# A decoder layer on one core: every engine's steps in an order written out tile by tile, in place of one repeated interleaving

## The chip, the cores and the metric

The kernel runs on one core of one Trainium2 chip. The core's engines are TensorE (PE, matmuls and transposes), VectorE (DVE), ScalarE (ACT), GpSimd (POOL) and SyncE (SP, which here only issues DMAs). Each has its own instruction stream, executes it in order, and meets the others through semaphores alone. The metric is the device time of one execution in microseconds.

## The reference

One decoder layer on x of shape (2, 512, 128), in float32, with a layer norm behind each of its three parts:

```
x = layernorm(x + linear_attention(x))     # relu(q), relu(k), 16 heads of 8, causal prefix sums of k v^T
x = layernorm(x + cross_attention(x, ctx)) # own layer norms, 16 heads of 64, softmax over 77 keys
x = layernorm(x + moe(x))                  # 8 experts, the best 2 per token, and a shared expert, silu(g) * u
```

The linear attention multiplies phi(q) with the running sum over the tokens of phi(k) v^T and divides by a scale times the position. In the last part every expert is computed for every token: up projection 128 to 384, silu of one half times the other, weighted by the token's share of the expert (zero for all but two), down projection 192 to 128.

## The kernel before, in words

The 1024 tokens are eight tiles of 128, four for each batch entry. A tile passes three stages:

- **Linear attention** (`qkv`, `phi_qk`, `keep_v`, `outer`, `outer_round`, `outer_rest`, `prefix`, `weighted_prefix`, `sum_d`, `turn_q`, `keep_q`, `earlier_tiles`, `update_state`, `add_earlier`, `over_denominator`, `turn_o`, `keep_o`, `proj`, `norm1`, `rsqrt1`). The products phi(k) v are formed on POOL in two halves (L402), split into a high and a low float32r part (ACT L551, POOL L407), and summed over the tokens before by a matmul with a triangular matrix (`prefix`, L777). DVE multiplies with phi(q) (L1070), sums (L1076), adds the earlier tiles (L1082) and divides (L1086).
- **Cross-attention** (`scale_z`, `turn_z`, `xn_full`, `xn_round`, `xn_rest`, `scores`, `maximum`, `exps`, `invert`, `normalise`, `turn_probs`, `keep_probs`, `attend`, `norm2`, `rsqrt2`, `scale_x2`). The weights are folded with the context into G (for the scores) and VW (for the output) in 23 groups `prepare(0)` to `prepare(22)` before the first tile needs them; each goes through one of four PSUM banks in turn (c0, c1, c2, y), and ACT or DVE copies it out (`prep_copy`), so group g waits for the copy of group g-4. `attend` waits for all of them.
- **Experts** (`turn_x2`, `x2_full`, `x2_round`, `x2_rest`, `logits`, `rank_experts`, `experts_above`, `choose_experts`, `up`, `tanh`, `gate_g`, `hidden`, `turn_hidden`, `keep_hidden`, `down`, `norm3`, `rsqrt3`, `result`). up(t, e) writes bank c[e % 3]; tanh (ACT), gate_g and hidden (DVE) read it; turn_hidden(t, p) transposes the experts 2p and 2p+1 into bank c[2p % 3], and keep_hidden (ACT) copies that to SBUF for down(t, p), which sums in bank y. So up(t, 3) waits for the copy behind turn_hidden(t, 0), and so on: three banks carry a chain of up, tanh, gate, hidden, transpose, copy, up.

Before anything, PE multiplies the identity with itself eleven times (`keep_clock`), and once more in front of some `prepare` groups. DVE works out the decay (`decay_abs`, `decay_log`, `decay_scale`: 23 small instructions, each waiting for the one before) for `over_denominator`.

The order of the work is written by hand for each engine, in a function `step(i)`: a list of pieces, of which `at(lag, piece)` runs piece for tile i - lag and `once(n, piece)` runs only in step n. `steps` calls it for every i from below 0 to past the last tile, so one interleaving comes back in all of them, with the tiles at its ends left out. For instance PE's step i holds qkv of tile i, the scores of tile i-1, attend and the experts 0 to 5 of tile i-2, and the rest of the experts of tile i-3:

```python
at(0, qkv)
at(2, attend, False)
at(2, attend, True)
at(3, turn_hidden, 2)
```

SP first issues the loads of the inputs and weights, and then, in a list of its own, for each tile the load of the next xT (which waits for `qkv` of an earlier one) and the store of a finished tile (which waits for `result`).

Of the kernel before, what the change touches and what calls it, by code (L numbers as in the profile page):

```python
# [30 lines left out]
TILES = B * T // P  # L31
# [40 lines left out]


def turns(i):


    def at(lag, piece, *args):
        t = i - lag
        if 0 <= t < TILES:
            piece(t, *args)  # L80

    def once(step, piece, *args):
        if i == step:
            piece(*args)
    return at, once


def steps(step, first, lag):


    for i in range(first, TILES + lag):
        step(i)


def decoder_layer(nc, x, xT, first, ctx, decay, k, q, wv, wo, wup, wdown, out):
    with ExitStack() as stack:
# [243 lines left out]
        def _(pool):  # L340
# [133 lines left out]
            def step(i):  # L474
                at, once = turns(i)
                at(0, outer, 0)
                at(0, outer, 1)
                at(2, rsqrt2)
                at(1, xn_rest)
                at(0, outer_rest, 0)  # L480
                at(2, x2_rest)
                once(1, wup_rest, 4)
                at(2, experts_above)
                once(-2, rsqrt_context)
                at(0, outer_rest, 1)
                once(0, wup_rest, 0)
                once(0, wup_rest, 1)
                once(2, wup_rest, 6)
                once(2, wup_rest, 7)
                once(0, wup_rest, 2)  # L490
                once(-3, first_constants)
                once(1, wup_rest, 5)
                at(1, normalise, 0)
                at(1, normalise, 1)
                at(1, normalise, 2)
                once(-1, more_constants)
                at(0, update_state)
                at(3, rsqrt3)
                once(2, wup_rest, 8)
                once(0, wup_rest, 3)  # L500
                at(0, rsqrt1)

            steps(step, -3, 3)

        @block.scalar
        def _(act):
# [115 lines left out]

            def step(i):
                at, once = turns(i)
                at(0, keep_v)
                once(0, prep_copy, 6)
                at(3, tanh, 5)
                at(0, outer_round, 0)
                at(3, keep_hidden, 2)
                at(1, xn_full)  # L630
                at(1, xn_round)
                once(-1, prep_copy, 4)
                once(0, round_causal)
                at(3, tanh, 6)
                once(1, prep_copy, 14)
                at(3, tanh, 7)
                at(2, x2_full)
                at(2, x2_round)
                at(0, keep_q)
                once(1, prep_copy, 16)  # L640
                once(2, wup_round, 7)
                at(3, tanh, 8)
                once(0, prep_copy, 7)
                once(-4, keep_context)
                at(0, outer_round, 1)
                at(3, keep_hidden, 3)
                at(2, exp_logits)
                once(0, wup_round, 0)
                at(1, exps, 0)
                at(2, tanh, 0)  # L650
                once(0, wup_round, 1)
                once(-2, prep_copy, 2)
                once(0, prep_copy, 8)
                at(2, tanh, 1)
                at(3, keep_hidden, 4)
                once(0, wup_round, 2)
                at(1, exps, 1)
                once(0, prep_copy, 9)
                at(2, tanh, 2)
                at(2, keep_hidden, 0)  # L660
                once(0, prep_copy, 10)
                once(-3, prep_copy, 0)
# [23 lines left out]
        def _(pe):  # L686
# [214 lines left out]
            def step(i):  # L901
                at, once = turns(i)
# [388 lines left out]
```

## Time and profile before

| | |
|---|---|
| three timed runs | 197.83, 203.74 (median), 206.76 us |
| the profiled execution | 197.11 us, its span 195.4 us |
| mean granted TensorE clock | 0.990 |
| busy in the span | PE 180.4 us (92%), its weight loads 159.6 (82%), DVE 141.2 (72%), ACT 125.3 (64%), POOL 114.1 (58%) |
| chain that ended last, by engine | PE 79%, DVE 8%, ACT 4%, DMA 4% |
| instructions | 3863 |

Busy time is the union of an engine's instructions in the trace. PE's instructions are of two kinds, the matmul and, overlapping it, the load of its weights (PEld). A float32 matmul leaves two records, a float32r matmul or a transpose one. The span is what lies between the first and the last instruction; the execution's time is 1.7 us longer. A line of the program can be that of a helper: all matmuls but the transposes are made in one (L688), so they are told apart by the tiles that they write and read.

### The profile page before, as it was taken

The page shows a single profiled execution, that of the slowest core. Times are in us where ns is not written, and L with a number is a line of the kernel's source. Part 1 is how long each engine was busy: PE and PEld are TensorE (multiplying, and loading weights), DVE is VectorE, ACT ScalarE, POOL GpSimd, SP SyncE. Part 2 cuts the span into 40 slices and gives each one's busy share as a digit, 9 for nine tenths or more (in the row PEclk, how much of TensorE's full clock was granted, in tenths as well). Part 3 has the DMA queues.
Part 4 walks back from the last instruction along what each step waited for, and adds up shares of the span by engine and source line. Part 5 has one row for each costly group of instructions (what it writes and reads, how often), then busy time and mean ns, then how long its engine had stood idle before and what let it go on. Part 6 is the DMA issues. An engine that isn't in the chain of part 4 may idle for free.

```text
span 195.4 us, 3863 instructions
## 1 busy us (share of the span) xinstructions
PE 180.4 (92%) x1188; PEld 159.6 (82%) x1188; DVE 141.2 (72%) x482; ACT 125.3 (64%) x500; POOL 114.1 (58%) x203
## 2 busy tenths in 40 slices
PE   6899989886989999999999999999999999999691
PEld 6797778774869889989899899889898888987580
DVE  2865763965896798599679977986898586575642
ACT  2238336966875897589559947975897479354240
POOL 3629868588859657774786588558657424130101
PEclk9999999999799999999999999999999999999999
DMA  4996000000000000000000000000000000000000
GB/s 116 337 412 265 3 15 0 2 18 1 0 0 17 0 2 0 18 0 0 3 27 0 2 18 27 0 0 5 13 2 3 15 0 0 3 13 0 0 13 13
DMA packets 3787, 6.67 MB, mean 34 GB/s; under 512 B 555, under 2 KB 2552, under 8 KB 3768
## 3 DMA queue, kind: packets, MB, share of 16 engines
q1 hardware_dynamic: 3624, 6.42, 9.5%
q8 instruction: 9, 0.15, 0.3%
q14 instruction: 10, 0.08, 0.1%
q10 hardware_dynamic: 144, 0.02, 0.1%
HBM read 5.91 MB, written 0.52 MB: 33 GB/s over the span
## 4 chain that ended last, share of the span: by engine, by line
PE 79%; DVE 8%; ACT 4%; DMA 4%; issue 2%; POOL 1%; SPq 1%; POOLq 0%; DVEq 0%
PE c L688 23%; PE b L688 18%; PE y L688 14%; PE c L884 6%; PE aS L688 5%; PE b L829 5%; PE aM L688 5%; DMA wv_sb<-in_wv 4%; ACT probs L584 2%; PE b L848 1%; DVE hid L1172 1%; DVE o_in L1076 1%; SPq L310 1%; ACT hT L621 1%; ACT th L613 1%
## 5 line engine op out<-in xcount | busy, mean ns | idle before, releaser
L584 ACT ACTIVATE probs<-b,top 128x77 f32<-128x77 f32 x128 | 40.2, 350 | 0.8 <-DVE top L1114 0.8
L445 POOL TENSOR_TENSOR probs<-probs,rden 128x462 f32<-128x462 f32 (+1 forms) x24 | 21.0, 875 | 24.1 <-DVE rden L1120 24.1
L688 PE MATMUL y<-wdown_sb,hT 128*128 128x128 f32 x224 | 32.9, 278 | 0.0
L621 ACT COPY hT<-c 128x384 f32<-128x384 f32 (+1 forms) x40 | 18.7, 467 | 21.1 <-PE c L884 21.1
L688 PEld LDWEIGHTS y<-wdown_sb,hT 128*128 128x128 f32 x224 | 29.8, 191 | 1.5
L584 ACT ACTIVATION_READ_ACCUMULATOR probs<-b,top 128x1 f32 x128 | 29.5, 232 | 0.0
L688 PE MATMUL c<-wup_high,x2T_high 128*128 128x384 f32 x72 | 28.2, 392 | 1.2 <-ACT hT L621 1.0
L613 ACT ACTIVATE th<-c 128x192 f32<-128x192 f32 x72 | 25.2, 352 | 6.4 <-PE c L688 5.7
L1164 DVE SCALAR_TENSOR_TENSOR act_g<-th,c 128x192 f32<-128x192 f32 x72 | 23.4, 341 | 6.5 <-ACT th L613 6.4
L688 PE MATMUL c<-wup_low,x2T_high 128*128 128x384 f32 x72 | 24.5, 340 | 0.0
L688 PE MATMUL c<-wup_high,x2T_low 128*128 128x384 f32 x72 | 24.4, 339 | 0.0
L1172 DVE SCALAR_TENSOR_TENSOR hid<-act_g,comb,c 128x192 f32<-128x192 f32 x64 | 24.1, 407 | 0.4
L884 PE MATMUL c<-ident,hid 128*128 128x128 f32 x112 | 19.3, 277 | 2.8 <-DVE hid L1172 2.8
L407 POOL TENSOR_TENSOR kv_low<-kv,kv_high 128x512 fp32r<-128x512 f32 x16 | 20.5, 1282 | 0.6 <-ACT kv_high L551 0.6
L402 POOL TENSOR_TENSOR kv<-phi,v 128x512 f32<-128x512 f32 x16 | 17.0, 1086 | 4.7 <-DVE phi L1061 4.2
L688 PE MATMUL b<-VW,PT 128*128 128x128 f32 x160 | 19.2, 275 | 0.0
L688 PEld LDWEIGHTS b<-VW,PT 128*128 128x128 f32 x160 | 18.6, 192 | 0.0
L688 PEld LDWEIGHTS c<-wup_high,x2T_high 128*128 128x128 f32 x72 | 14.0, 194 | 5.4 <-ACT hT L621 4.4
L884 PEld LDWEIGHTS c<-ident,hid 128*128 128x128 f32 x112 | 13.5, 143 | 4.4 <-DVE hid L1172 4.0
L1114 DVE TENSOR_REDUCE top<-b 128x6 f32<-128x462 f32 (+1 forms) x24 | 13.9, 578 | 3.8 <-PE b L688 3.8
L551 ACT CAST kv_high<-kv 128x512 fp32r<-128x512 f32 x16 | 10.0, 626 | 8.8 <-POOL kv L402 8.8
L829 PE MATMUL b<-ident,probs 128*128 128x128 f32 x80 | 13.3, 281 | 1.0 <-POOL probs L445 1.0
(171 smaller groups left out, 406.1 us busy)
## 6 DMA issues: line engine op xcount, KB each, us to landing
wup_sb<-in_wup SPq DMA_DIRECT2D x3, 576.0 KB, 10.0
wdown_sb<-in_wdown SPq DMA_DIRECT2D x1, 896.0 KB, 12.6
q_sb<-in_q SPq DMA_DIRECT2D x1, 581.0 KB, 6.1
wo_sb<-in_wo SPq DMA_DIRECT2D x1, 512.0 KB, 7.6
x_sb<-in_x SPq DMA_DIRECT2D x1, 512.0 KB, 8.4
out<-out_sb SPq DMA_DIRECT2D x8, 64.0 KB, 1.6
xTt<-in_xT SPq DMA_DIRECT2D x7, 64.0 KB, 2.5
k_sb<-in_k SPq DMA_DIRECT2D x1, 384.8 KB, 4.9
```

What stands on the lines that cost most here:

```text
L402: pool.tensor_tensor(kv[:, halves(j), :, :], k_, v_, ALU.mult).then_inc(kv_ready, 1)
L407: pool.tensor_tensor(kv_low[:, j, :], kv[:, halves(j), :, :].rearrange("p h e d -> p (h e d)"), kv_high[:, j, :].bitcast(F32), ALU.subtrac ...
L445: pool.tensor_tensor(w, w, rden[:, h0:h1].unsqueeze(2).to_broadcast([P, h1 - h0, S]), ALU.mult).then_inc(p_ready, 1)
L584: last = act.activation(probs[:, h * S:(h + 1) * S], (b0, b1, b0)[g][:, (h - h0) * S:(h - h0 + 1) * S], ACT.Exp, bias=top[:, h:h + 1], acc ...
L613: act.activation(th[:, e % 3, :], c[e % 3][:, 0:HALF], ACT.Tanh, scale=0.5).then_inc(th_ready, 1)
L621: act.copy(hT[:, p, 0:w], c[2 * p % 3][:, 0:w]).then_inc(hT_ready, 1)
L688: return pe.matmul(ps, lhsT, rhs, start=start, stop=stop)
L829: last = pe.transpose((b1, b0, b1)[g][:, (j - j0) * P:(j - j0 + 1) * P], probs[:, j * P:(j + 1) * P], ident[:, :])
L884: last = pe.transpose(c[2 * p % 3][0:w, j * P:(j + 1) * P], hid[:, p, j * P:j * P + w], ident[:, :])
L1114: dve.tensor_reduce(top[:, h0:h1], ps, X, ALU.max, negate=True).then_inc(max_ready, 1)
L1164: dve.scalar_tensor_tensor(act_g[:, e % 3, :], th[:, e % 3, :], 1.0, c[e % 3][:, 0:HALF], ALU.add, ALU.mult).then_inc(gated_ready, 1)
L1172: dve.scalar_tensor_tensor(hid[:, e // 2, e % 2 * HALF:(e % 2 + 1) * HALF], act_g[:, e % 3, :], comb[:, e:e + 1] if e < E else 0.5, c[e % ...
```

## The change

`turns`, `steps` and the `step` functions of the four compute engines go. In their place every engine has its pieces written out as one list of calls. Each list holds the same calls as before, each exactly once (POOL 124, ACT 267, PE 320, DVE 323); the pieces themselves, with their waits and signals, are not touched, nor is SP's list. The order within each engine differs from tile to tile. Of the pairs of calls on an engine, 87 stand the other way round on POOL, 308 on ACT, 523 on PE and 456 on DVE.

```diff
-def turns(i):
-    def at(lag, piece, *args):
-        t = i - lag
-        if 0 <= t < TILES:
-            piece(t, *args)
...
-def steps(step, first, lag):
-    for i in range(first, TILES + lag):
-        step(i)
...
         def _(pool):
-            def step(i):
-                at, once = turns(i)
-                at(0, outer, 0)
-                at(0, outer, 1)
-                at(2, rsqrt2)
-                at(1, xn_rest)
-                at(0, outer_rest, 0)
...
-            steps(step, -3, 3)
+            first_constants(); rsqrt_context(); more_constants(); outer(0, 0); outer(0, 1); outer_rest(0, 0)
...
+            outer(4, 0); rsqrt1(3); outer_rest(4, 0); outer(4, 1); rsqrt2(2); xn_rest(3); outer_rest(4, 1)
+            experts_above(2); x2_rest(2); normalise(3, 0); normalise(3, 1); normalise(3, 2); update_state(4)
...
         def _(act):
+            exp_decay(); keep_context(); keep_v(0); keep_q(0); outer_round(0, 0); prep_copy(0); prep_copy(2)
...
+            tanh(5, 8); exps(7, 0); keep_hidden(5, 3); exp_logits(6); keep_hidden(5, 4); tanh(6, 0); tanh(6, 1)
...
         def _(pe):
-            def step(i):
-                at, once = turns(i)
-                at(0, qkv)
-                once(1, prepare, 13)
-                once(-2, prepare, 3)
-                at(2, attend, False)
-                at(2, attend, True)
...
-            steps(step, -4, 3)
+            qkv(0); turn_context(); prepare(0); prepare(1); turn_q(0); prepare(2); earlier_tiles(0); prepare(3)
+            prepare(4); prepare(5); prefix(0, 0); prepare(6); prefix(0, 1); prepare(7); prepare(8); prepare(9)
+            prepare(10); turn_o(0); proj(0); prepare(11); prepare(12); qkv(1); turn_z(0); prepare(13); prepare(14)
+            scores(0, 0); prepare(15); prepare(16); prefix(1, 0); prepare(17); scores(0, 1); turn_q(1); prefix(1, 1)
+            scores(0, 2); earlier_tiles(1); prepare(18); prepare(19); turn_probs(0, 0); prepare(20); prepare(21)
+            turn_o(1); prepare(22); proj(1); turn_probs(0, 1); turn_probs(0, 2); qkv(2); attend(0, False)
+            attend(0, True); turn_z(1); turn_q(2); turn_x2(0); scores(1, 0); logits(0); prefix(2, 0); scores(1, 1)
...
+            turn_hidden(1, 1); attend(2, True); turn_q(4); up(1, 5); turn_z(3); prefix(4, 0); up(1, 6); down(1, 0)
+            turn_hidden(1, 2); turn_x2(2); scores(3, 0); up(1, 7); up(1, 8); down(1, 1); logits(2); earlier_tiles(4)
+            prefix(4, 1); scores(3, 1); turn_hidden(1, 3); turn_hidden(1, 4); down(1, 2); scores(3, 2); up(2, 0)
+            up(2, 1); down(1, 3); down(1, 4); turn_probs(3, 0); turn_o(4); up(2, 2); turn_probs(3, 1); proj(4)
+            turn_hidden(2, 0); turn_probs(3, 2); qkv(5); up(2, 3); up(2, 4); attend(3, False); turn_hidden(2, 1)
...
+            attend(6, False); turn_hidden(5, 1); attend(6, True); up(5, 5); turn_z(7); down(5, 0); up(5, 6)
+            turn_hidden(5, 2); scores(7, 0); up(5, 7); turn_x2(6); up(5, 8); down(5, 1); logits(6); scores(7, 1)
+            turn_hidden(5, 3); turn_hidden(5, 4); up(6, 0); up(6, 1); up(6, 2); down(5, 2); scores(7, 2)
+            turn_hidden(6, 0); down(5, 3); up(6, 3); down(5, 4); up(6, 4); turn_hidden(6, 1); turn_probs(7, 0)
+            turn_probs(7, 1); up(6, 5); turn_probs(7, 2); attend(7, False); attend(7, True); up(6, 6)
+            turn_hidden(6, 2); down(6, 0); up(6, 7); up(6, 8); turn_x2(7); down(6, 1); logits(7); turn_hidden(6, 3)
+            up(7, 0); up(7, 1); down(6, 2); turn_hidden(6, 4); down(6, 3); turn_hidden(7, 0); up(7, 2); up(7, 3)
+            up(7, 4); down(6, 4); turn_hidden(7, 1); up(7, 5); up(7, 6); down(7, 0); turn_hidden(7, 2); down(7, 1)
+            up(7, 7); up(7, 8); down(7, 2); turn_hidden(7, 3); turn_hidden(7, 4); down(7, 3); down(7, 4)
...
         def _(dve):
+            context_stats(); decay_abs(); context_scale(); phi_qk(0); decay_log(); decay_scale(); prep_copy(1)
+            weighted_prefix(0, 0); prep_copy(3); prep_copy(5); prep_copy(6); weighted_prefix(0, 1); sum_d(0)
...
+            hidden(1, 5); scale_x2(2); weighted_prefix(4, 0); gate_g(1, 6); hidden(1, 6); maximum(3, 0); gate_g(1, 7)
+            hidden(1, 7); gate_g(1, 8); rank_experts(2); hidden(1, 8); weighted_prefix(4, 1); maximum(3, 1); sum_d(4)
+            invert(3, 0); maximum(3, 2); add_earlier(4); choose_experts(2); invert(3, 1); over_denominator(4)
+            gate_g(2, 0); gate_g(2, 1); hidden(2, 0); invert(3, 2); hidden(2, 1); norm3(1); norm1(4); phi_qk(5)
...
+            hidden(6, 7); rank_experts(7); gate_g(6, 8); hidden(6, 8); choose_experts(7); gate_g(7, 0); gate_g(7, 1)
+            hidden(7, 0); hidden(7, 1); gate_g(7, 2); hidden(7, 2); gate_g(7, 3); hidden(7, 3); norm3(6); gate_g(7, 4)
+            hidden(7, 4); gate_g(7, 5); hidden(7, 5); gate_g(7, 6); hidden(7, 6); gate_g(7, 7); hidden(7, 7)
+            gate_g(7, 8); hidden(7, 8); result(6); norm3(7); result(7)
```

## Rows read from the trace of the kernel before

**Rows 1.** Busy time by stretch: start:end, length, engines (instructions), granted clock, DMA.
```profile
0.00:42.07 42.07, 37.47 (x221) 31.73 (x221) 26.31 (x77) 23.20 (x73) 26.86 (x54) 1.00 0.37 134
...
60.65:133.78 73.13, 73.12 (x514) 66.90 (x513) 60.75 (x215) 55.37 (x236) 50.32 (x85) 1.00 0.03 8
...
151.41:168.69 17.28, 16.55 (x114) 14.65 (x113) 12.10 (x45) 11.84 (x55) 6.70 (x14) 1.00 0.01 4
168.69:195.40 26.71, 20.05 (x132) 16.97 (x131) 13.36 (x51) 8.54 (x25) 3.31 (x9) 0.99 0.03 8
...
47.90:51.40 3.50, 3.50 (x12) 3.11 (x13) 2.80 (x9) 3.12 (x17) 2.67 (x6) 0.53 0.00 0
```

**Rows 2.** Who waited for whom: us in total, times, longest.
```profile
PE aM L688 <- DVE r L1098: 1.0, 2, 0.5
```

**Rows 3.** Timeline of PE in the head: start, length, instruction, idle time before it.
```profile
6.44 0.47 PE L703 MATMUL y<-ident,cnorm 77*96 77x77 f32 x2
7.47 1.84 PE L688 MATMUL c<-cnT,k_sb 96*128 96x154 f32 x12 [0.57 <-ACT cnT L521]
...
11.96 0.60 PE L688 MATMUL aM<-first_sb 128*128 128x256 f32 x2
...
12.62 0.43 PE L688 MATMUL c<-cnT,wv_sb 96*128 96x154 f32 x2
```

**Rows 4.** Timeline of DVE and POOL in the head.
```profile
5.64 0.17 DVE L993 TENSOR_SCALAR sp_m<-decay_sb 128x32 f32<-128x32 f32 x1
...
10.48 0.95 DVE L1013 RECIPROCAL inv_den<-inv_den 128x128 f32<-128x128 f32 x1
...
11.47 0.64 DVE L1045 COPY kvT<-c 128x462 f32<-128x462 f32 x1
...
13.33 2.09 POOL L402 TENSOR_TENSOR kv<-phi,v 128x512 f32<-128x512 f32 x2 [4.19 <-DVE phi L1061]
```

**Rows 5.** Timeline of PE behind attend(0).
```profile
46.85 0.33 PE L848 MATMUL b<-ident,x 128*128 128x128 f32 x1 [1.55 <-DVE x L1133]
```

**Rows 6.** Timeline of DVE in a steady tile, from weighted_prefix(6, 0) on.
```profile
123.01 0.69 DVE L1070 TENSOR_TENSOR qS<-phi,aS 128x512 f32<-128x512 f32 x1
...
125.40 0.18 DVE L1120 RECIPROCAL rden<-den 128x6 f32<-128x6 f32 x1
...
127.25 0.47 DVE L1114 TENSOR_REDUCE top<-b 128x4 f32<-128x308 f32 x1
...
128.95 0.34 DVE L1164 SCALAR_TENSOR_TENSOR act_g<-th,c 128x192 f32<-128x192 f32 x1
129.21 0.28 DVE L1082 TENSOR_TENSOR o_sum<-o_in,aM 128x128 f32<-128x128 f32 x1
```

**Rows 7.** Timeline of PE in the same tile, from scores(5, 1) to down(3, 3).
```profile
122.74 0.37 PE L688 MATMUL b<-G_high,xnT_high 128*128 128x462 f32 x1
...
125.22 0.48 PE L688 MATMUL aS<-kv_high,causal_r 128*128 128x512 f32 x1
...
126.56 0.30 PE L688 MATMUL b<-G_high,xnT_high 128*128 128x308 f32 x1
...
126.97 0.49 PE L884 MATMUL c<-ident,hid 128*128 128x128 f32 x3
127.30 0.83 PE L688 MATMUL y<-wdown_sb,hT 128*128 128x128 f32 x6
```

**Rows 8.** Timeline of PE between attend(6) and attend(7).
```profile
154.34 0.30 PE L801 MATMUL b<-ident,z 128*128 128x128 f32 x1 [0.20 <-DVE r L1125]
...
160.74 0.38 PE L884 MATMUL c<-ident,hid 128*128 128x128 f32 x2
161.65 0.45 PE L688 MATMUL c<-wup_high,x2T_high 128*128 128x384 f32 x1 [0.53 <-ACT hT L621]
```

**Rows 9.** Timeline of PE in the tail: turn_hidden(7, 2), and the last two `down`.
```profile
185.03 0.55 PE L884 MATMUL c<-ident,hid 128*128 128x128 f32 x3 [1.26 <-DVE hid L1172]
...
189.67 1.53 PE L688 MATMUL y<-wdown_sb,hT 128*128 128x128 f32 x10
```

More of the change, by code:

```diff
@@ new lines, in _ @@
+            turn_o(1); prepare(22); proj(1); turn_probs(0, 1); turn_probs(0, 2); qkv(2); attend(0, False)
+            attend(0, True); turn_z(1); turn_q(2); turn_x2(0); scores(1, 0); logits(0); prefix(2, 0); scores(1, 1)
+            earlier_tiles(2); up(0, 0); up(0, 1); prefix(2, 1); up(0, 2); scores(1, 2); turn_hidden(0, 0)
+            turn_probs(1, 0); up(0, 3); up(0, 4); turn_o(2); turn_probs(1, 1); proj(2); turn_probs(1, 2); qkv(3)
+            attend(1, False); turn_hidden(0, 1); attend(1, True); up(0, 5); turn_z(2); turn_q(3); down(0, 0); up(0, 6)
@@ new lines, in _ @@
+            turn_hidden(0, 2); prefix(3, 0); scores(2, 0); up(0, 7); turn_x2(1); up(0, 8); earlier_tiles(3); logits(1)
+            prefix(3, 1); scores(2, 1); turn_hidden(0, 3); down(0, 1); down(0, 2); up(1, 0); up(1, 1)
+            turn_hidden(0, 4); scores(2, 2); down(0, 3); turn_o(3); down(0, 4); turn_probs(2, 0); up(1, 2); proj(3)
+            turn_hidden(1, 0); turn_probs(2, 1); qkv(4); up(1, 3); up(1, 4); turn_probs(2, 2); attend(2, False)
+            turn_hidden(1, 1); attend(2, True); turn_q(4); up(1, 5); turn_z(3); prefix(4, 0); up(1, 6); down(1, 0)
@@ new lines, in _ @@
+            scores(4, 0); up(2, 7); turn_x2(3); up(2, 8); prefix(5, 1); earlier_tiles(5); logits(3); down(2, 1)
+            turn_hidden(2, 3); scores(4, 1); down(2, 2); up(3, 0); scores(4, 2); down(2, 3); turn_o(5); up(3, 1)
+            turn_hidden(2, 4); turn_probs(4, 0); proj(5); down(2, 4); up(3, 2); turn_hidden(3, 0); turn_probs(4, 1)
+            qkv(6); up(3, 3); up(3, 4); turn_probs(4, 2); attend(4, False); turn_hidden(3, 1); attend(4, True)
+            up(3, 5); turn_q(6); up(3, 6); turn_z(5); prefix(6, 0); turn_hidden(3, 2); down(3, 0); turn_x2(4)
@@ new lines, in _ @@
+            up(3, 7); up(3, 8); down(3, 1); logits(4); earlier_tiles(6); prefix(6, 1); scores(5, 0); turn_hidden(3, 3)
+            turn_hidden(3, 4); scores(5, 1); up(4, 0); up(4, 1); down(3, 2); down(3, 3); scores(5, 2); down(3, 4)
+            up(4, 2); turn_o(6); turn_hidden(4, 0); turn_probs(5, 0); proj(6); up(4, 3); qkv(7); up(4, 4)
+            turn_probs(5, 1); turn_q(7); turn_probs(5, 2); turn_hidden(4, 1); attend(5, False); earlier_tiles(7)
+            attend(5, True); up(4, 5); up(4, 6); turn_z(6); prefix(7, 0); down(4, 0); turn_hidden(4, 2); turn_x2(5)
@@ new lines, in _ @@
+            gate_g(0, 4); norm2(1); gate_g(0, 5); hidden(0, 4); hidden(0, 5); gate_g(0, 6); scale_x2(1); hidden(0, 6)
+            maximum(2, 0); weighted_prefix(3, 0); gate_g(0, 7); hidden(0, 7); rank_experts(1); gate_g(0, 8)
+            weighted_prefix(3, 1); maximum(2, 1); sum_d(3); hidden(0, 8); add_earlier(3); invert(2, 0)
+            over_denominator(3); choose_experts(1); gate_g(1, 0); maximum(2, 2); gate_g(1, 1); invert(2, 1)
+            hidden(1, 0); hidden(1, 1); norm3(0); norm1(3); invert(2, 2); gate_g(1, 2); result(0); phi_qk(4)
```

288 lines of the change are left out of this document (87 added, 201 removed).

## Prediction

> **What bounds the kernel now.** I read the windows first, then the waits, then the timeline of each stage. TensorE (PE) is the bound: from the second attend to the sixth, four tile periods, it is busy 73.12 of 73.13 us, 18.28 a tile, and VectorE (DVE) 60.75 [rows 1]. The idle time that shows lies at the ends: 4.6 us of the first 42.07, 0.7 in the stretch before the last attend, 6.7 of the last 26.7. But busy is not unstalled, since a matmul's record runs over the start of the next. Laying the 514 matmuls of the four periods at the lower quartile of the start-to-start spacing of their shape, I count 17.3 us of work in a period, so about 1.0 a tile is stall under the records. After the last matmul, which ends near 191.2 [rows 9], 4.2 us follow: the last normalisation and the store.
>
> The set of instructions, waits and DMAs stays. SyncE's list is untouched; its loads of the next xT still wait for qkv, and its stores for `result`, which the new order puts some steps later but always a tile period before the next one needs `out_sb`. So the sum is only about who waits for whom, stage by stage.
>
> **Head, up to attend(0).** Both orders put exactly the same PE steps ahead of attend(0): all 23 `prepare`, qkv(0 to 2), and tiles 0 and 1 up to their projections, with the softmax of tile 0. Only waits can change. The new order begins with qkv(0), which before came at 11.96 and took 0.66 [rows 3]. That moves tile 0's chain forward: Pool, which stood idle 4.19 us waiting for phi until 13.33 [rows 4], can start `outer` that much sooner, as soon as its constants are done. But qkv(0) stands ahead of `turn_context`, so cnT and `prepare(0)` are 0.66 later, and the cnT wait of 0.57 [rows 3] stays. And on DVE `phi_qk(0)` now stands ahead of `decay_log` and `decay_scale`. That chain ran from 5.64 to 11.43, 5.8 us in one piece with `prep_copy(1)` right behind it at 11.47 [rows 4]. Now phi begins at about 7.3 (6.44, where the warm-up ends and `turn_context` began [rows 3], + 0.66 + 0.2) and takes 0.42, the chain runs 7.75 to 13.55, and the copy of 0.64 ends at 14.2. PE reaches `prepare(5)`, which needs that bank, at 12.9 (qkv 0.66, context, cnT wait, `prepare` 0 to 4, turn_q, earlier_tiles): a new wait of 1.3 us. Against it stand waits that go: most of the 1.0 for r1 in front of qkv(1) and qkv(2) [rows 2], now covered by `prepare` steps, and some in front of the transposes of probs. Continuing the walk I get qkv(1) at 25.3 in both kernels and attend(0) at 41.65 against 42.07. Term: **-0.4**; bounds +1.3 (only the new wait counts) and -2.5 (all idle time but the first 1.6 and the cnT wait goes).
>
> **Fill, attend(0) to attend(1).** Every engine has nearly the order of before up to `turn_hidden(0, 0)`. In particular turn_x2(0) still stands ahead of scores(1, 0), so the 1.55 us in which PE waits for x2 of tile 0 [rows 5] stays, and so does, I assume, what follows it: from 47.9 to 51.4 the granted clock is 0.53 [rows 1], about its lower level of 1.2 GHz, after a stretch in which PE stood still half of the time. Twelve matmuls took 3.5 us there in place of some 1.9. Term: **0**; bounds -1.6 (the clock stays up) and +1.6 (it falls once more elsewhere).
>
> **Steady tiles.** I walk the period from attend(2) to attend(3) in the new lists. Tight spot: on DVE `choose_experts` and `sum_d` now stand ahead of `over_denominator`, on which `turn_o` waits. From weighted_prefix(4, 1) to o DVE does: the prefix product, a maximum, rank to comb (123.01 to 125.40, 2.39, the same three steps in another order), sum_d with the last maximum and a reciprocal (127.25 to 128.95, 1.70), one more reciprocal 0.1 and two adds like that of 0.28 [rows 6]: 4.75. It starts 0.27 after PE has left the prefix (122.74 to 123.01 [rows 6, 7]), and PE sees the result 0.06 later: 5.1. PE has meanwhile: the stretch 122.74 to 127.30 (4.56) holds nearly the same steps; less the prefix and the `up` behind it, 1.34 (125.22 to 126.56, a wait included), plus two `down` of 0.67 and 0.44 and three transposes of 0.33 (126.97 to 127.30, so 0.11 for one) [rows 7]: 4.66. So `turn_o` waits 0.4. Behind it on PE's queue are up(2, 2), turn_probs and proj, which ACT and DVE wait for; norm1 follows behind two gates, two hiddens and norm3 on DVE, and I estimate as much again in front of qkv(5). 17.3 + 0.9 = 18.2 against 18.28. Term for four periods: **-0.3**; bounds -4.0 (no stall left) and +4.0 (the new waits come on top of the old 1.0).
>
> **Last tiles.** Between attend(6) and attend(7) before, up(6, 2) waited from 160.88 to 161.65 for the copy behind `turn_hidden(5, 4)`, issued at 160.74 [rows 8]. Now that transpose comes two `up` earlier and the copy is covered: 0.77. turn_z(7) goes behind up(5, 5), which covers its 0.20, and down(6, 0), some 0.67, moves behind attend(7). Together 1.6 at most. Tile 7's softmax on ACT has no less to do, so PE may only trade one wait for another: I take **-1.0**, bounds 0 and -1.6.
>
> **Tail, after attend(7).** Here the chain up, tanh, gate, hidden, transpose, copy, up through three PSUM banks decides: turn_hidden(7, 2) starts at 185.03 after 1.26 us of idle PE [rows 9]. The new DVE order does hidden(7, 2) ahead of gate_g(7, 3), so hidden(7, 3) no longer waits for it: 0.33 once. up(7, 6) and down(7, 1) go into waits, and the last transpose goes ahead of a `down`; of the 1.53 for the last ten matmuls [rows 9] nothing goes. Term: **-0.7**; bounds 0 and -1.4.
>
> Sum: 197.11 - 0.4 + 0 - 0.3 - 1.0 - 0.7 = **194.7 us**, 1.2% under the profiled execution. That execution is at the lower end of the runs shown (197.83 to 206.76, median 203.74); the same step below that median would read 201.3.
>
> **Rivals.**
> 1. Faster: PE's stalls in the steady tiles vanish. PE's weight loads fill 66.90 of the 73.13 us [rows 1], so 6.2 us there are not needed for loading; with the stall of 1.0 a tile gone, four periods give 4.0 instead of 0.3, and the time is 191.0; with the clock up as well 189.4. For it: every tile has its own order, so a wait that came back in each period need not. Against it: DVE, 60.75 busy plus the gaps between its linked instructions, has little slack to follow. The Trainium skill, "Perfetto Trace Analysis", section "Identifying the Most-Contended Engine", has a rule for this reading: matmul busy time is no good measure of how near PE is to its limit, and the weight load's busy share is. By that rule the room in the steady part is 6.2 us and not 0.01; the 1.0 a tile that I find under the records agrees that there is some. Chance 0.28.
> 2. Slower: DVE becomes the bound. Place: `over_denominator` and norm1 behind `choose_experts`. Price: the 0.9 a tile walked above comes on top of the old stalls in the six periods from tile 1 on, and the walk is short by as much again where Pool's second `outer_rest` delays comb; 1.0 a tile is 6.0, less the 2.1 of the ends: 201.0. It decides once o comes more than 1 us after PE has reached `turn_o`. Against it: DVE is idle 3 us in a period. Chance 0.13.
> 3. Nothing moves: the ends are chains through four engines, so a wait that goes in one place is paid in the next; 196.5 to 198. Chance 0.12. That the change does not do what it says can be left out: each list holds every step of before exactly once.
>
> **How the numbers follow.** The forecast has 0.47, with 193.2 to 196.5 as its own range. The range 189.4 to 202 takes in rival 1 with the clock up, rival 2, and the forecast at the level of the median; some 2 in 10 stay outside. About 2% (3.9 us, below 193.2 or above 201.0) is what a measurement can tell here. Faster: rival 1 and a little of the forecast, 0.33. Slower: rival 2 and little else, 0.14. Within: 0.53.
>
> **What the trace of the changed kernel would show.** Head: `prep_copy(1)` on DVE ends near 14.2, a PE wait of over 1 us in front of prepare(5), attend(0) near 41.7. Fill: a wait for x2 of about 1.5 us, and a slice of low clock behind it. Steady: attends 18.2 apart, a wait at turn_o ended by DVE's o; attends 17.5 apart would be rival 1, 19 apart rival 2. Last: no wait at up(6, 2). Tail: about 26.0 us from the start of attend(7) to the end, against 26.7, though down(6, 0) now lies in it. The prediction is wrong if attend(0) is more than 1.5 us away from its place, or the period leaves 18.0 to 18.5.

## The result, and the profile after

The changed kernel takes **222.0 us** (median of four runs, 219.9 to 222.4). The ratio to the kernel before is **1.123, with a 95% interval from 1.114 to 1.133**: slower, and far outside the forecast range. The times of the kernel before spread from 196 to 210 us with how long TensorE's clock stays down in a run, and the ratio is taken over its runs near 197. The profiled execution of the changed kernel took 222.33 us with a span of 220.6, 25.2 more than the span of before.

Its page has the busy time of each engine, PE's in 40 slices of 5.5 us, and the granted clock:

```profile
PE 200.2 (91%) x1188; PEld 174.9 (79%) x1188; DVE 153.4 (70%) x482; ACT 126.6 (57%) x500; POOL 113.8 (52%) x203
...
PE   7837999999997799998999999999999998998892
...
PEclk9995555555797999999999999999999999999998
```

The instructions are the same, yet PE is busy 200.2 us where before it was busy 180.4 (37.47 up to attend(0) [rows 1] and 142.90 behind it). In the third slice PE is busy for three tenths only, and from the fourth to the tenth the clock is at 0.5, its level of 1.2 GHz. The windows of the same trace, cut at these places and at the attends (columns as in [rows 1]), divide the loss:

```profile
0.00:13.03 13.03, 10.88 (x63) 10.37 (x63) 6.84 (x21) 4.64 (x10) 8.24 (x29) 1.00 0.82 258
13.03:17.98 4.95, 0.00 (x1) 0.00 (x1) 4.52 (x12) 0.55 (x1) 1.26 (x1) 0.93 1.02 417
17.98:58.28 40.30, 39.85 (x123) 31.79 (x124) 14.65 (x35) 13.86 (x49) 13.48 (x18) 0.50 0.02 5
...
63.21:80.90 17.69, 14.19 (x77) 11.74 (x78) 12.30 (x37) 12.39 (x53) 13.44 (x20) 0.90 0.01 4
80.90:158.51 77.61, 75.31 (x520) 67.98 (x519) 68.17 (x219) 56.81 (x238) 51.26 (x84) 1.00 0.03 7
158.51:176.03 17.52, 17.27 (x121) 15.73 (x120) 14.30 (x49) 13.25 (x58) 10.27 (x18) 1.00 0.02 6
176.03:194.24 18.21, 17.61 (x120) 15.50 (x119) 13.42 (x47) 12.82 (x58) 7.20 (x16) 1.00 0.02 5
194.24:220.60 26.36, 20.52 (x139) 17.85 (x137) 14.99 (x53) 8.61 (x26) 4.68 (x13) 0.96 0.03 8
```

attend(0) starts at 63.21 in place of 42.07 [rows 1]: **+21.1**. From there to the end it is 157.4 in place of 153.3: **+4.1**; the four steady periods alone have +4.5 (77.61 against 73.13 [rows 1]). In the third row PE is busy 39.85 of 40.30 us and works at half the clock all the while: prepare(6), with the two throw-away matmuls in front of it, takes 2.40 us there, 19.51 to 21.91, where a `prepare` of the same eight matmuls took 1.30 before.

What comes ahead of that is in the timelines of DVE and POOL in the same trace (start, length, instruction, idle time before it). The lines are renumbered: the decay chain of [rows 4] is L915 to L935 here, `prep_copy` L967, GpSimd's `outer` L381 and `outer_rest` L386.

```profile
8.76 0.19 DVE L918 TENSOR_TENSOR sp_z<-sp_y,sp_w 128x32 f32<-128x32 f32 x1
8.99 0.19 DVE L919 TENSOR_TENSOR sp_w<-sp_z 128x32 f32<-128x32 f32 x1
9.21 0.93 DVE L920 TENSOR_SCALAR sp_p<-sp_w 128x32 f32<-128x32 f32 x1
10.18 4.42 DVE L922 SCALAR_TENSOR_TENSOR sp_p<-sp_p,sp_w 128x32 f32<-128x32 f32 x7
14.63 0.19 DVE L923 SCALAR_TENSOR_TENSOR sp_p<-sp_p,sp_z 128x32 f32<-128x32 f32 x1
...
8.99 2.14 POOL L381 TENSOR_TENSOR kv<-phi,v 128x512 f32<-128x512 f32 x2
11.45 1.31 POOL L386 TENSOR_TENSOR kv_low<-kv,kv_high 128x512 fp32r<-128x512 f32 x1 [0.32 <-ACT kv_high L519]
13.06 1.26 POOL L386 TENSOR_TENSOR kv_low<-kv,kv_high 128x512 fp32r<-128x512 f32 x1 [0.29 <-ACT kv_high L519]
```

The seven steps of the polynomial took 4.42 us; before, the same seven took 1.55, 0.19 each:

```profile
7.23 1.55 DVE L1000 SCALAR_TENSOR_TENSOR sp_p<-sp_p,sp_w 128x32 f32<-128x32 f32 x7
```

The records of the changed kernel one by one: four take 0.19, and three take 1.00, 1.16 and 1.29, each of these ending some 0.05 us after one of POOL's four products. The step ahead of them (L920) took 0.93 in the same way. Together that is 3.6 us, and it goes straight to PE, which has reached prepare(5) and waits for the copy behind the chain. The waits of PE up to 64 us (engine, line waited for, total, times, longest):

```profile
PE c L633 <- DVE kvT L967: 4.9, 1, 4.9
PE b L633 <- POOL ident L331: 1.6, 1, 1.6
PE c L633 <- ACT cnT L489: 0.6, 1, 0.6
```

So the theory for the experiments: (1) GpSimd's products block DVE's steps; PE stands still for 4.95 us and not 1.3. (2) That stretch sends the clock down, and it stays down for 41 us. (3) The +4.1 behind attend(0) are the same blocking in the steady tiles.

### The profile page after: what moved, and what is told of

Read it like the earlier page. It is cut to its first block, busy times and chain, and to the rows that moved or that the text cites. A ratio compares the mean times of both kernels' runs of the same rounds, so it can differ in the third digit from the quotient of the medians.

```text
span 220.6 us, 3863 instructions
## 1 busy us (share of the span) xinstructions
PE 200.2 (91%) x1188; PEld 174.9 (79%) x1188; DVE 153.4 (70%) x482; ACT 126.6 (57%) x500; POOL 113.8 (52%) x203
## 4 chain that ended last, share of the span: by engine, by line
PE 63%; DVE 23%; ACT 5%; issue 4%; POOL 3%; POOLq 0%; DVEq 0%
PE c L633 19%; PE b L633 17%; PE y L633 10%; PE c L829 4%; PE aS L633 4%; PE aM L633 4%; PE b L774 3%; DVE hid L1094 3%; DVE act_g L1086 2%; ACT probs L552 2%; DVE sp_p L922 2%; DVE qS L992 2%; DVE o_in L998 2%; DVE out_sb L1108 2%; DVE top L1036 1%
## 5 line engine op out<-in xcount | busy, mean ns | idle before, releaser
L581 ACT ACTIVATE th<-c 128x192 f32<-128x192 f32 x72 | 23.7, 341 | 18.3 <-PE c L633 18.0
L1086 DVE SCALAR_TENSOR_TENSOR act_g<-th,c 128x192 f32<-128x192 f32 x72 | 24.4, 346 | 9.6 <-ACT th L581 9.0
L552 ACT ACTIVATION_READ_ACCUMULATOR probs<-b,top 128x1 f32 x128 | 28.6, 223 | 0.0
L1094 DVE SCALAR_TENSOR_TENSOR hid<-act_g,comb,c 128x192 f32<-128x192 f32 x64 | 25.3, 406 | 1.0
L386 POOL TENSOR_TENSOR kv_low<-kv,kv_high 128x512 fp32r<-128x512 f32 x16 | 20.5, 1287 | 2.8 <-ACT kv_high L519 2.7
L633 PE MATMUL b<-VW,PT 128*128 128x128 f32 x160 | 20.2, 275 | 0.0
L633 PEld LDWEIGHTS b<-VW,PT 128*128 128x128 f32 x160 | 19.1, 192 | 0.2 <-issue 0.2
L381 POOL TENSOR_TENSOR kv<-phi,v 128x512 f32<-128x512 f32 x16 | 17.0, 1074 | 0.7 <-DVE phi L983 0.7
L829 PEld LDWEIGHTS c<-ident,hid 128*128 128x128 f32 x112 | 12.7, 139 | 5.7 <-DVE hid L1094 4.6
L369 POOL TENSOR_TENSOR wup_low<-wup_sb,wup_high 128x384 fp32r<-128x384 f32 x9 | 9.0, 1009 | 12.1 <-ACT wup_high L509 12.1
L633 PE MATMUL b<-ident 128*128 128x128 f32 x46 | 13.6, 445 | 1.6 <-POOL ident L331 1.6
## 6 DMA issues: line engine op xcount, KB each, us to landing
wup_sb<-in_wup SPq DMA_DIRECT2D x3, 576.0 KB, 10.6
```

The lines of the kernel that those rows point to most:

```text
L369: pool.tensor_tensor(wup_low[:, e, :], wup_sb[:, e, :], wup_high[:, e, :].bitcast(F32), ALU.subtract).then_inc(wup_low_ready, 1)
L381: pool.tensor_tensor(kv[:, halves(j), :, :], k_, v_, ALU.mult).then_inc(kv_ready, 1)
L386: pool.tensor_tensor(kv_low[:, j, :], kv[:, halves(j), :, :].rearrange("p h e d -> p (h e d)"), kv_high[:, j, :].bitcast(F32), ALU.subtrac ...
L552: last = act.activation(probs[:, h * S:(h + 1) * S], (b0, b1, b0)[g][:, (h - h0) * S:(h - h0 + 1) * S], ACT.Exp, bias=top[:, h:h + 1], acc ...
L581: act.activation(th[:, e % 3, :], c[e % 3][:, 0:HALF], ACT.Tanh, scale=0.5).then_inc(th_ready, 1)
L633: return pe.matmul(ps, lhsT, rhs, start=start, stop=stop)
```

## The experiments

The kernel before took 196 to 210 us in the 51 runs beside these.

**Head and rest apart.** The steps are split into the head (all that TensorE does ahead of attend(0), and the other engines' steps of those tiles) and the rest, and each part has either order.

```diff
 # every engine's list
-new order of the head, new order of the rest
+e4: old order of the head, new order of the rest
+e5: new order of the head, old order of the rest
```

> On all four engines the steps ahead of attend(0) in the order of before, all others in the new order. Theory (the head costs 21 us, the rest 4): attend(0) near 42.1 and 157.4 behind it, about 201. Rival (the rest is slower only because it follows a bad head): about 197. Rival (the head and the rest cost about the same): near 209.

> The reverse: the steps ahead of attend(0) in the new order, all others in the order of before. Theory: attend(0) near 63.2, clock at half from 18 to 57, and 153.3 behind it, about 218. Rival (the clock needs the new order of the rest to fall or to stay down): about 200.

The new head with the old rest took 216.1 to 218.6 us in four runs, and its profile has the loss in the head alone:

```profile
0.00:62.88 62.88, 54.72 (x221) 45.61 (x221) 30.24 (x78) 22.84 (x73) 26.88 (x55) 0.67 0.25 90
62.88:216.10 153.22, 143.03 (x968) 127.84 (x968) 114.14 (x405) 102.20 (x428) 87.07 (x148) 0.98 0.02 7
```

153.22 behind attend(0) is the old order's 153.33. The old head with the new rest gave 200.89 once, as the theory has it, and 209.1 to 212.5 three times; the profile is one of the latter:

```profile
25.16:45.64 20.48, 20.09 (x64) 16.46 (x65) 7.06 (x17) 7.65 (x33) 9.00 (x11) 0.50 0.01 4
51.07:207.30 156.23, 143.89 (x970) 127.40 (x968) 122.99 (x405) 103.20 (x428) 86.90 (x149) 1.00 0.02 7
```

The clock can go down in the old head as well, here for 20.5 us. It fell at 25.16, between waits of 0.45 and 0.54 us; the longer ones, 1.36 for cnT and 0.63 for a load, end by 9.8 us. The 156.23 behind attend(0) is 1.2 less than the 157.4 of the changed kernel, which has the clock at half once more there, from 68.5 to 71.9; this run hasn't. So the two parts add up, but (2) is not yet told apart from a clock that falls in either head now and then.

**The idle stretch and the clock.** TensorE works on throw-away matmuls while it waits; the copy comes no sooner.

```diff
+                if g == 5:
+                    keep_clock(22)
                 if g >= len(prep_banks):
                     prepared(pe, [g - len(prep_banks)])
```

> The changed kernel with 22 throw-away matmuls of the warm-up's kind on TensorE ahead of prepare(5), which do nothing but keep TensorE at work while it waits for VectorE's copy. No order is changed and the copy still ends near 17.9. Theory (the idle stretch is what drops the clock): the granted clock stays at 1.0, attend(0) comes about 27.4 us behind prepare(5), near 45.5, and the kernel takes about 204 to 206. Rival (the head's new order drops the clock whatever the idle stretch): half clock from 18 to 57 again, about 221.

204.6 us, median of ten runs: nine took 203.8 to 205.5, one 213.7 at a mean clock of 0.94, of which there is no trace (ratio to the kernel before 1.039, 1.035 to 1.043). The windows of the profile:

```profile
0.00:45.58 45.58, 42.16 (x265) 36.77 (x265) 30.05 (x78) 22.34 (x73) 26.99 (x55) 1.00 0.35 124
45.58:202.80 157.22, 144.98 (x968) 128.86 (x968) 122.94 (x405) 103.72 (x428) 86.68 (x148) 0.98 0.02 7
13.00:18.00 5.00, 4.96 (x44) 4.77 (x43) 4.37 (x11) 0.40 (x1) 1.11 (x1) 1.00 0.96 385
```

With PE at work the clock stays at 1.00 to attend(0), which comes at 45.58 and not 63.21. That sizes both parts of the head's +21.1: **17.6 are the clock, 3.5 the rest of the new head** (45.58 against 42.07), about the 3.6 us by which the chain is longer. It shows (2): no order was changed.

**Who lengthens the chain.** Two runs take POOL's products away from it.

```diff
 # e1, VectorE's list
-context_scale(); phi_qk(0); decay_log(); decay_scale(); prep_copy(1)
+context_scale(); decay_log(); decay_scale(); prep_copy(1); phi_qk(0)
 # e3, GpSimd's outer(0, 0), VectorE's list untouched
+                if t == 0 and j == 0:
+                    pool.wait_ge(dve_prep, 24)
```

> The changed kernel with one move on VectorE: decay_log, decay_scale and prep_copy(1) go back ahead of phi_qk(0). Theory (GpSimd's outer and outer_rest hold up VectorE's decay steps): with phi later, GpSimd has nothing to multiply while the chain runs, so the chain takes about 5.8 us again (steps of the polynomial about 0.19 each), prep_copy(1) ends near 12.2 and the 4.95 us in front of prepare(5) go; TensorE waits some 2.2 us for phi at turn_q(0) instead. If the half clock hangs on the long idle stretch, attend(0) comes near 44 and the kernel takes about 203. Rival (the chain is long because of where it stands, not because of GpSimd): it stays at 9 us. Rival on the clock (the clock falls behind any idle stretch of some 2 us in the head): half clock again, about 218.

> The changed kernel with one wait more: GpSimd's first outer(0, 0) waits until VectorE has finished decay_scale. VectorE's order is untouched, so the chain stands behind phi_qk(0) as in the changed kernel and only GpSimd's products move out of its way. Theory (GpSimd's products block the chain's steps): each step of the polynomial takes about 0.19 again, the chain 5.8 us, prep_copy(1) ends near 14.3 and prepare(5) waits 1.3 us and not 4.95. Rival (the chain is slow for its place in VectorE's order): 9.3 us as before, wait near 5. TensorE then waits some 1.5 us more at prefix(0, 0), whose operand comes later; whether the clock falls on 1.3 plus 1.5 the theory doesn't say: about 205 if it stays up, 218 if it falls for as long as in the changed kernel.

In the second, e3, the chain stands exactly where the change put it, and DVE's timeline has:

```profile
9.73 1.55 DVE L924 SCALAR_TENSOR_TENSOR sp_p<-sp_p,sp_w 128x32 f32<-128x32 f32 x7
...
13.97 0.64 DVE L969 COPY kvT<-c 128x462 f32<-128x462 f32 x1
```

1.55 again, and the copy ends at 14.6. This shows (1): the place of the chain costs nothing, POOL's products do. The Trainium skill, "SBUF — State Buffer", section "SBUF: two separate sides", has the mechanism: VectorE and GpSimd share one pair of ports to SBUF as an exclusive lock; a GpSimd step, or a VectorE step with two SBUF inputs (against a GpSimd step that reads SBUF) or in a mode that uses both ports, holds it for the whole instruction, and the other is fully blocked. The trace of the changed kernel agrees: the seven steps have two SBUF inputs, and the three of them that meet a product end 0.05 us behind it.

The rest of the expectation missed. PE's timeline:

```profile
16.24 2.42 PE L635 MATMUL c<-cnT,wv_sb 96*128 96x154 f32 x8 [3.70 <-ACT kvT L502]
```

PE now waits 3.70 us one step earlier, at prepare(4), for ScalarE's prep_copy(0), which stands behind `outer_round(0, 0)` on ScalarE and so behind the late product. The clock went down for 44 us, and the run took 221.7. The run with the decay steps first has the chain at 5.9 us, TensorE waits 2.12 us for phi, and it has half clock from 11.74 to 18.57 only; attend(0) came at 46.11, where 44 was expected, and the run took 204.14.

**Three moves in the old order.** Do the moved steps alone bring the loss?

```diff
 # e8, order of before: TensorE and VectorE
+qkv(0); turn_context(); prepare(0); ...
+context_scale(); phi_qk(0); decay_log(); decay_scale(); prep_copy(1); ...
 # e8b, in addition ScalarE
+keep_context(); keep_v(0); outer_round(0, 0); prep_copy(0); ...
```

> The order of before with two of the change's moves alone: qkv(0) at the front of TensorE's list and phi_qk(0) ahead of decay_log on VectorE. ScalarE keeps its order, in which keep_v(0) comes behind prep_copy(4), so GpSimd's outer starts near 13. Theory (the chain is slow only beside GpSimd's products): the chain takes 5.8 to 6 us, prep_copy(1) ends near 14.3, TensorE waits 1.3 to 1.8 us at prepare(5), attend(0) near 43.5; about 198.5 if the clock stays up. Rival (the place behind phi costs the chain its 9 us by itself): a wait near 5, attend(0) near 47 or, with the clock down, near 62.

> As the run with phi_qk(0) and qkv(0) moved in the order of before, and in addition keep_v(0) and outer_round(0, 0) go ahead of prep_copy(0) on ScalarE, so that GpSimd has its operands while VectorE's chain runs. Theory: three of GpSimd's four products fall on the chain, which takes 8 to 9 us; prepare(5) waits 3.5 to 5 us, the clock falls to half behind it and stays there for tens of us; attend(0) 58 to 64 and about 213 to 219, with everything behind attend(0) as before (153 us). Rival: no more than the 1.3 to 1.8 us of the run without that move, about 199.

The first took 198.09 us (one run of each), with the chain's seven steps at 1.55 and 0.96 us of idle PE ahead of prepare(5). The second took 217.99. The timelines of its DVE and PE:

```profile
9.05 4.17 DVE L921 SCALAR_TENSOR_TENSOR sp_p<-sp_p,sp_w 128x32 f32<-128x32 f32 x7
...
16.61 0.88 PE L632 MATMUL c<-cnT,wv_sb 96*128 96x154 f32 x2 [3.44 <-DVE kvT L966]
```

and its windows, half clock and all behind attend(0):

```profile
16.29:57.25 40.96, 39.66 (x124) 31.54 (x125) 13.63 (x33) 12.80 (x40) 14.63 (x19) 0.50 0.07 25
63.91:216.20 152.29, 141.80 (x970) 126.44 (x968) 114.51 (x405) 102.02 (x428) 87.12 (x149) 0.99 0.03 7
```

phi ahead of the chain is harmless as long as POOL has no v to multiply it with. Once v is early too, the 20 us are there. It takes both moves.

**The head with one step moved back.**

```diff
-context_scale(); phi_qk(0); decay_log(); decay_scale(); prep_copy(1)
+context_scale(); decay_log(); phi_qk(0); prep_copy(1); decay_scale()
```

> The changed kernel with one move on VectorE: decay_log goes ahead of phi_qk(0), and phi_qk(0) and prep_copy(1) stand between decay_log and decay_scale. The logarithm then runs before GpSimd has operands (5.5 to 9.3), phi comes at 9.3, in time for turn_q(0) near 9.95, and the copy ends near 10.7, two us before TensorE reaches prepare(5). Theory: no idle stretch in the head beyond the 0.57 for cnT, the clock stays up, attend(0) 40.5 to 42.5 as forecast for the new head, the rest as in the changed kernel (157.4): 199.5 to 201.5. Rival (the new head's other orders cost too): attend(0) at 44 or later with the clock up.

Three of four runs took 199.6 to 200.3 us at a clock of 0.993 to 0.995. With 156.3 behind attend(0), as the profile has it, and 1.8 around the span, that puts attend(0) near 42.0, where the forecast had it; this is worked out, as none of the three has a trace. The profile is of the fourth (215.4): there PE waits 1.54 us at prefix(0, 1), for `weighted_prefix(0, 0)`, which stands behind decay_scale, on which POOL's products now fall; the expectation had no such wait. The clock is at half from 17.70 to 51.83. Whether the other three had the wait too, and kept the clock, isn't known.

**The steady tiles.** e6 replaces POOL's `outer` and `outer_rest` from tile 2 on by a selection over as many columns, e10 cuts these, `update_state` and `normalise` to a few columns; e7 and e11 do the same in the order of before. What these steps compute is then left out.

```diff
-pool.tensor_tensor(kv[:, halves(j), :, :], k_, v_, ALU.mult).then_inc(kv_ready, 1)
+pool.affine_select(out=flat, in_=flat, ...).then_inc(kv_ready, 1)             # e6, e7, t >= 2
+pool.tensor_tensor(kv[:, j * H // 2, 0, :], phi[:, D:D + HD], v[:, 0:HD], ...) # e10, e11, t >= 2
```

> The changed kernel, its order and waits untouched; from tile 2 on GpSimd's outer and outer_rest are affine_selects over the same 512 columns, which read one operand and are known from the head to run beside VectorE without holding it up, so kv and its low part are not computed there. Theory (the steady tiles are longer because GpSimd's two-operand work now falls on VectorE's scale_z, scale_x2 and result, 7.1 us of stretched instructions in four periods against 1.5 before): z, x and out_sb go back to 0.3 to 0.5 us each and a tile from attend(1) to attend(5) takes 18.3 to 18.7 in place of 19.4. Rival (the new order has longer waits of its own): 19.2 or more. The head stays as it is, attend(0) near 63.

> The same replacement of outer and outer_rest from tile 2 on (kv and its low part not computed there) in the order of before on all engines, as the control: what the replacement gives where VectorE was hardly held up. Theory: 18.28 a tile goes to 18.1 to 18.3. Rival (shorter or earlier GpSimd work speeds up any order): the same gain as in the changed order, some 0.8 a tile.

> The changed kernel, its order and waits untouched; from tile 2 on all of GpSimd's large two-operand steps (outer, outer_rest, update_state, normalise) work on a few columns only, so kv, the state and the softmax's division are left out for the most part. Theory (what is left of the steady loss, 18.69 against 18.28 with the products replaced, is VectorE held up by the state's and the softmax's steps): z, x, out_sb and chosen are back at 0.3 to 0.5 us and a tile from attend(1) to attend(5) takes 18.3 or less. Rival (the rest is waits of the new order itself): 18.6 or more.

> The same small steps from tile 2 on in the order of before, as the control: the same parts are left out. Theory: VectorE was hardly held up there, so 18.28 a tile stays within 0.1. Rival (lighter work on GpSimd shortens any order): 18.0 or less, and then the gain in the changed order has to be measured against that.

The four took 215.78 (e6), 198.08 (e7), 217.74 (e10) and 202.38 us (e11), one run each. The selections took 0.62 us and not 1.07 or 1.28, and they hold DVE up too (see the last section), so e6 lightens POOL's load and doesn't remove it; the controls answer for what shorter steps give in any order. The windows of the four periods, and of all behind attend(0), of e6:

```profile
61.67:214.10 152.43, 142.53 (x968) 127.82 (x968) 117.73 (x405) 103.24 (x428) 73.76 (x148) 1.00 0.02 7
77.75:152.52 74.77, 74.32 (x521) 68.20 (x519) 64.40 (x219) 56.49 (x238) 42.36 (x86) 1.00 0.03 7
```

of e10:

```profile
63.58:216.00 152.42, 143.38 (x968) 129.19 (x968) 115.22 (x405) 103.14 (x428) 47.81 (x148) 0.99 0.02 7
80.51:154.44 73.93, 73.80 (x520) 68.14 (x519) 62.63 (x219) 56.26 (x238) 25.14 (x86) 1.00 0.03 8
```

and of e11, the control:

```profile
47.30:200.60 153.30, 142.68 (x970) 127.77 (x968) 113.38 (x405) 102.12 (x427) 47.80 (x149) 0.98 0.02 7
65.85:138.99 73.14, 73.12 (x515) 66.92 (x513) 60.34 (x215) 55.35 (x236) 23.89 (x85) 1.00 0.03 8
```

In the old order POOL's load makes no difference: 18.28 a tile with the whole of it, with the selections (e7: 73.13) and with next to none. In the new order a tile takes 19.40, 18.69 and 18.48. So 0.71 of the 1.12 us hang on the products and 0.21 on POOL's other steps. The 0.20 left, between theory and rival, are no waits that show (PE is idle 0.13 us in e10's four periods): between attend(1) and attend(5) the new order has `up(0, 5)`, `turn_hidden(0, 1)`, `down(0, 0)` and turn_q(7), which the old one has outside, and lacks only `up(4, 5)` and `down(4, 0)`. Counted over all behind attend(0), where both do the same work, the new order takes 152.42 us in e10 and the old one 153.30 in e11, against 157.4 and 153.3 with POOL's whole work; in all four the clock is at half once for 3.4 us there, ahead of the last 2 us. (In e6 it isn't, so its 152.43 is to be held against the old order without that fall, 152.29 in e8b.) This shows (3) as far as the rest's whole loss hangs on POOL's load.

Where it falls is seen in DVE's groups over the four periods of the changed kernel (busy time, mean ns of one, idle time before them):

```profile
L1028 DVE TENSOR_SCALAR z<-r,mv,rstd 128x128 f32<-128x128 f32 x4 | 4.1, 1020 | 1.6 <-POOL rstd L410 1.6
L1055 DVE TENSOR_SCALAR x<-r,mv,rstd 128x128 f32<-128x128 f32 x4 | 3.1, 773 | 0.5 <-POOL rstd L431 0.5
L1108 DVE TENSOR_SCALAR out_sb<-r,mv,rstd 128x128 f32<-128x128 f32 x3 | 2.4, 790 | 0.0
```

These three normalisations go from SBUF to SBUF. In the four periods of the kernel before they were:

```profile
L1106 DVE TENSOR_SCALAR z<-r,mv,rstd 128x128 f32<-128x128 f32 x4 | 1.4, 342 | 0.0
L1133 DVE TENSOR_SCALAR x<-r,mv,rstd 128x128 f32<-128x128 f32 x4 | 1.9, 470 | 3.0 <-POOL rstd L452 3.0
L1186 DVE TENSOR_SCALAR out_sb<-r,mv,rstd 128x128 f32<-128x128 f32 x3 | 1.0, 325 | 0.0
```

So they take 9.6 us in place of 4.3; in e10 the means are 342, 513 and 416. How that reaches PE, in the timelines of DVE, POOL and PE behind attend(2):

```profile
102.42 1.28 DVE L1028 TENSOR_SCALAR z<-r,mv,rstd 128x128 f32<-128x128 f32 x1 [1.23 <-POOL rstd L410]
...
104.32 0.34 DVE L1047 SCALAR_TENSOR_TENSOR r<-r,rstd,b 128x128 f32<-128x128 f32 x1
...
102.34 1.27 POOL L386 TENSOR_TENSOR kv_low<-kv,kv_high 128x512 fp32r<-128x512 f32 x1
...
104.81 0.30 PE L746 MATMUL b<-ident,z 128*128 128x128 f32 x1 [0.76 <-DVE r L1047]
```

z starts 0.08 us after `outer_rest` and ends 0.08 after it; norm2 (`r`) comes three steps later on DVE, and turn_z stands still for it. POOL makes z late in a second way: mean and variance were ready at 98.77, but `rsqrt1(3)` stands behind `outer(4, 0)` in POOL's list, so rstd came at 102.38 and DVE was idle for 1.23 us. The stretch (0.94) and this wait are each longer than turn_z's 0.76, e6 and e10 lighten both, and no run tells the share of each in the loss. With 342 ns for each of the four z, the old order had one alignment of the two engines for all tiles, and a good one.

**Parts put together.** c1 has the order of before, but the new one between attend(0) and attend(1) and from attend(7) on.

> A mixture: the order of before, except between attend(0) and attend(1) and from attend(7) on, where each engine has its steps in the relative order of the changed kernel. Theory (what the change does to a stretch stays there): head as before 42.1, fill 17.6 in place of 18.5, steady and last tiles as before, tail 26.4 in place of 26.7: about 195.8 where the clock behaves as in the profile of before. Rival (the gains of fill and tail are paid by the neighbouring stretches, as steps are only moved over the border): 197 to 198.

Five of ten runs took 198.8 to 199.2 us, the other five 205.7 to 211.4 at a mean clock of 0.957 or less; the ratio, over the former, is 1.010 (1.001 to 1.019). The rival held, and more: the stretch behind attend(0) took 20.48 us in place of 18.58. The shorter fill of the changed kernel (17.69) was no gain: three steps with 12 matmuls lie behind attend(1) there, which the old order has ahead of it. Why the same steps took 1.9 us more in c1 was not followed further. The tail alone kept its 26.36.

**Filled waits.** b2 is the order of before with the new tail and throw-away matmuls in four waits; b3 has three more.

```diff
+keep_clock(2); prepare(0)        # b2, b3; so too proj(0), qkv(1)
+keep_clock_y(6); turn_x2(0)      # b2, b3: the same into bank y
+keep_clock(2); prepare(2)        # b3; keep_clock_y(3); turn_probs(0, 1); keep_clock_y(2); qkv(2)
```

> The order of before with throw-away matmuls in four of TensorE's waits (two ahead of prepare(0), proj(0) and qkv(1), six ahead of turn_x2(0)), and from attend(7) on the relative order of the changed kernel. Theory: the fall of the clock from 48.1 to 51.5 goes (1.6 us), the tail gives 0.35, so about 195.1 where the clock stays up, and the head's own falls, which the times of before from 203 to 210 us at a mean clock of 0.92 to 0.95 point to, come less often than in 8 of 13 runs. Rival (a wait of half a us isn't what sends the clock down): about 197 at best, and as many of the longer times as before.

> The run with the filled waits and the new tail, with throw-away matmuls in three more waits of the head: two ahead of prepare(2), three ahead of turn_probs(0, 1) and two ahead of qkv(2). If stretches in which TensorE stands still are what lets the clock fall in some of the runs, the longer times (one in four there at 200.05, six of seven of before at 200 to 209) become rarer still, and the kernel takes 195.8 to 196.4. Rival (something else sends it down): as many longer times as with four waits filled, or more.

b2 took 196.2 us (four runs, 195.8 to 200.1), b3 **196.2 (twelve runs, 195.8 to 199.1)**, where 17 runs of the kernel before beside b3 had a median of 200.4 (196.2 to 209.2). The mean clock is 0.991 or more in all twelve of b3, and was under 0.98 in eight of those 17. Against the runs of before near 197 the ratio is 0.997 (0.993 to 1.001): no difference is shown there. b3's windows:

```profile
0.00:43.11 43.11, 40.40 (x247) 34.82 (x247) 26.41 (x77) 23.22 (x73) 26.91 (x54) 1.00 0.39 131
43.11:60.76 17.65, 15.86 (x104) 13.19 (x103) 13.08 (x40) 12.49 (x54) 14.83 (x23) 1.00 0.01 4
```

The fall at 48 us is gone (17.65 in place of 18.58), and attend(0) comes 1.0 later (43.11 against 42.07). What was bought is that the longer times didn't come in these twelve runs; which of the seven fillers does it isn't told apart. One source of the longer times shows in e11's old head: there PE waits 2.16 us for cnT, in front of prepare(0), and the clock is at half from 8.10 to 18.34.

## Why the prediction was wrong

1. **Head: -0.4 forecast, +21.1 measured.** The walk held as far as TensorE's own queue goes: prepare(5) was reached at 13.03 (12.9 in the walk), the new wait was named, with its place and its releaser. The step that failed is "the chain runs 7.75 to 13.55": it ran from 7.95 to 17.25. Its 5.8 us came from rows where POOL wrote constants and then stood idle [rows 4], and a few sentences earlier the same prediction had moved POOL's products to just that time, as a gain. The price of an instruction was carried to a place with another neighbour. So the wait was 4.95 and not 1.3, above the bound given.
2. **The clock had no term in the head.** It stood in the fill alone, at 1.6 either way. Behind the longer wait it cost 17.6 us. Nothing in the rows of before has a half clock of that length; [rows 1] has 3.5 us of it behind the wait of 1.55 [rows 5], and the bound was taken from there. That a longer stretch in which PE stands still costs more than itself was there to be seen, how much was not.
3. **Fill: 0 forecast, -0.9 measured.** The wait for x2 (1.23 us at 68.07) and the slice of low clock behind it (68.5 to 71.9) came as forecast. The -0.9 is work that moved over the border.
4. **Steady tiles: -0.3 forecast, +4.5 measured.** The wait of 0.4 at turn_o isn't there: behind attend(2), o is ready at 115.08 and TensorE gets to turn_o(4) at 115.50. The waits are at turn_z, the transpose of x2 and turn_hidden, for DVE steps; PE's idle time in the four periods is 2.30 us, and 0.13 in e10. Some 0.8 of the +4.5 stays in e10 (73.93 against 73.14), with the steps that lie inside the border in the new order. The durations of [rows 6] were taken over unchanged, as in the head. Rival 2 had the sign, its place was wrong (`over_denominator`, where it was the three normalisations and POOL's rstd ahead of them), and its 201.0 held no clock. Rival 1's stalls under the records did not go: e10's four periods take no less than e11's, and the 0.9 us by which its whole rest is shorter are idle time of PE (9.0 against 10.6 us).
5. **Last tiles: -1.0 forecast, +0.8 measured** (17.52 + 18.21 against 17.63 + 17.28). up(6, 2) no longer waits, as forecast, but up(6, 0) does, 0.35 for the copy of hT, and scores(7, 1) 0.26 for `lg`; and 12 matmuls that lay ahead of attend(6) come behind it, against 6 that go.
6. **Tail: -0.7 forecast, -0.35 measured** (26.36 against 26.71), with `down(6, 0)`, some 0.67, now in it.

Both conditions under which the prediction called itself wrong came about: attend(0) is 21.6 us from its place, the period is 19.4. The sum of the stretches, 21.1 - 0.9 + 4.5 - 0.1 + 0.9 - 0.3 = 25.2, is the whole difference of the spans.

## What to carry to other kernels

A duration read from a trace belongs to its neighbours: before a DVE step is moved, look at what GpSimd does at its new time, and price a short SBUF-to-SBUF step beside a GpSimd product as if it ended with the product. A list written for each tile gives up alignments that one repeated interleaving had tile after tile without anyone having asked for them. And a stretch in which TensorE stands still early in a kernel is priced with the clock behind it; throw-away matmuls in the wait are a cheap test of whether order or clock is what costs.

## What the runs showed of the hardware

The clock, once at half, stayed there for very different times with TensorE hardly ever idle: 6.8 us with a wait of 2.12 (e1), 10.2 with 2.16 (e11), 34.1 with 1.54 (e9, and in three other runs of e9 the mean clock of 0.993 or more leaves no room for it), 41.0 with 3.44 (e8b), 4.95 (the changed kernel) and 4.97 (e5), 44.4 with 3.70 (e3), 20.5 in e4, where no wait was over 1.4 but the 1.6 at the start that every run has. The Trainium skill, "TensorE: Matmul & The Clock Gate", section "Part 1: The HAM clock gate (the "warmup" mystery)", says that activity releases the throttle. In the changed kernel PE was busy 39.85 of 40.30 us and was granted 0.50 all the while, with a `prepare` of 2.40 us in place of 1.30; the measurement decides. What ended those stretches, and why a wait of 1.55 us was followed by 3.4 us of half clock (the kernel before) and one of 1.54 by 34.1 (e9), no run here tells apart.

Selections on POOL were expected to run beside DVE's normalisations without holding them up. They do hold them up: in e6 two z of 0.41 and 0.66 us and an x of 0.56 each end 0.08 us after a selection of 0.62. The longest x of e6 and of e10, 1.03 us in both, ends 0.08 after a `wup_rest` of POOL, which neither run shortens.
